# Looking up an expert's first overflow tile one expert ahead, for every expert, in a layer of two-loop mixture-of-experts on one core

## The chip, the cores and the metric

The kernel runs on one core of one Trainium2 chip. The metric is the device time of one execution in microseconds. An execution has TensorE (PE in the rows), VectorE (DVE), ScalarE (ACT), GpSimd (POOL) and SyncE (SP), which run side by side and meet by semaphores. Every engine takes its own instructions in the order of the program.

## The reference

With x of 1354 rows and 512 columns, and adj a sparse 1354 x 1354 matrix:

```python
x = x + (adj @ (layernorm(x) @ weight) + bias)
z = layernorm(x)
for _ in range(2):                       # LOOPS
    t = z * rsqrt(mean(z*z) + 1e-6) * norm_w
    combine = two of four groups by softmax, in each the better of its two experts   # [T, 8]
    h = silu(einsum('td,efd->tef', t, w1))          # 8 experts, F = 1024
    y = einsum('tef,edf->ted', h, w2)
    z = z + einsum('ted,te->td', y, combine)
x = x + z
```

Each token goes to two of eight experts, so an expert gets some 338 of 1354 tokens on average, but the number differs by expert.

## The kernel before

Tokens are handled in tiles of P = 128 rows, of which there are 11. Every float32 product is made of three float32r products (high by high, high by low, low by high), so weights and activations are split into a high part by ScalarE (`split_hi`, L498) and a low part by VectorE (`lo`, L862). The first 160 us are the graph convolution and the routing of the first loop.

Then come two loops (L) over eight experts (e), numbered through as k = 8L + e. For each expert M = 3 tiles of its tokens are always processed; what goes beyond 384 tokens is an overflow tile. The order of an expert on each engine is the order of its code:

- TensorE: the first layer, 8 blocks of 12 matmuls with 384 columns (L798 to L800); overflow tiles, if any; then the second layer, tile by tile, 24 matmuls of 512 columns each (L841 to L843). Behind the first of these tiles it transposes the first tokens of the next expert (`turn_x(k + 1, 0)`, L663 by way of `turn`), behind the second the other two. A transposition waits for VectorE's `scale` (L1076).
- VectorE: `take_y` of the last tile of the expert before; then for each of 8 blocks a low half of w2 (four of them), the search for the tokens of the next expert (`find`, three of them, L1097, with `found`), and the low half of the hidden block (`h_lo`); the copy of `slot_ov` (L1162) with a wait for its end; overflow tiles; then four low halves of w1 of the next expert with its three `scale` between them; `take_y` and `x_lo` for the first two tiles.
- ScalarE: silu of the blocks, high halves of w2, w1 and the transposed tokens.
- GpSimd: issues all indirect DMAs, in one software queue: three gathers of rows of z into `xin`, three of the weights `wsel`, overflow tiles, then for each tile the add of the result to z for the next loop (first loop only) and to `out`. Each add to out waits until the add before has landed.
- SyncE: issues the loads of w1, w2 and the counts, each after VectorE has used up what lay in the buffer.

How many overflow tiles an expert has is known only at run time. `tables` (L976) writes, for each loop, the running number of the first overflow tile after each expert. The helper `overflow` (L278) reads the end number into a register of each engine and enters a loop over the tiles from `start` to `end` only if there are any; `first_overflow` (L288) waits for the table and reads the first number at the start of each loop. All semaphores of the overflow tile count by this running number g, which starts at 1.

In the loop of an overflow tile (`over`), VectorE counts which tokens belong to it (L1166), fills the indices `idx_ov` and `idx_out_ov`, and GpSimd gathers the rows `xin_ov` and the weights `wsel_ov` (on `s_ox`); VectorE scales them (L1177, `s_os`), TensorE transposes them (L805), and then the tile goes through both layers (L814 to L816 with 128 columns, L823 to L825) and its result `y_ov` is added by GpSimd, which reports the end of the tile on `s_oend`. For indices beyond the tokens of an expert the gather takes rows of a pad.

```python
pe.wait_ge(s_os, g)                      # L804, first lines of TensorE's over(g)
turn(xt_ps[:, 0, :], xin_ov[:, 0:D], s_ot)
pe.wait_ge(s_oxl, g)
```

## Time and profile before

| | us |
|---|---|
| median of 3 runs | 855.9 (855.1 to 855.96) |
| the profiled execution | 857.25 |
| its span, first to last instruction | 855.4 |
| TensorE busy | 768.0 (90%), 3851 matmuls |
| VectorE busy | 527.1 (62%) |
| ScalarE busy | 341.9 (40%) |
| GpSimd busy | 243.2 (28%) |
| mean granted TensorE clock | 0.918 of full speed |
| bytes read and written by DMA | 104.13 MB and 30.35 MB, 157 GB/s |
| chain that ended last | TensorE 76%, VectorE 12%, issue 4%, DMA 3% |

The chain is followed back from the last instruction to what released each step; its shares tell which engine's work sets the end. A busy share alone does not. The granted clock is 1.00 at 2.4 GHz and 0.50 at 1.2 GHz. "Idle before" in a timeline row is the bracket at its end: how long the engine had waited and for what.

### The profile page before, as it was taken

The numbers are of one execution on the slowest core, as the hardware profiler recorded it, in microseconds if no ns is written. First come the engines' busy times: TensorE is split into PE (matmuls) and PEld (weight loads), VectorE is DVE, ScalarE is ACT, GpSimd is POOL, SyncE is SP. The second block draws the span as 40 slices with busy tenths as digits, with TensorE's granted clock in tenths as the row PEclk, the third lists the DMA queues.
The fourth block names the chain that finished last, engine by engine and source line by source line (L and its number), as shares of the span: only waits on it lengthen the run. The fifth ranks groups of instructions, "written<-read, shape, count | busy, mean of one in ns | idle before, by whom it ended". The sixth has DMA issues, their size and how long they took to land.

```text
span 855.4 us, 10784 instructions
## 1 busy us (share of the span) xinstructions
PE 768.0 (90%) x3851; PEld 679.6 (79%) x3851; DVE 527.1 (62%) x956; ACT 341.9 (40%) x602; POOL 243.2 (28%) x177
## 2 busy tenths in 40 slices
PE   5999999369999999999995957999993999999995
PEld 4778788268989989889894946798993989889894
DVE  6846875558668677686653254776864147686641
ACT  4424433424445436444362432444541225444350
POOL 0000000105374463644625010515433012432502
PEclk9999999669999999999998556999996599999998
DMA  7755465617887977879758311856672045666213
GB/s 240 148 192 197 173 212 181 220 58 241 187 184 214 211 204 178 191 237 194 174 149 172 125 32 57 250 142 161 194 185 88 2 122 146 182 207 168 52 26 37
DMA packets 56669, 135.51 MB, mean 158 GB/s; under 512 B 13888, under 2 KB 13888, under 8 KB 56592
## 3 DMA queue, kind: packets, MB, share of 16 engines
q1 hardware_dynamic: 40592, 102.27, 35.3%
q0 software_dynamic: 16000, 32.23, 22.7%
q8 instruction: 46, 0.75, 0.4%
q14 instruction: 31, 0.25, 0.1%
HBM read 104.13 MB, written 30.35 MB: 157 GB/s over the span
## 4 chain that ended last, share of the span: by engine, by line
PE 76%; DVE 12%; issue 4%; DMA 3%; ACT 2%; DVEq 1%; POOL 1%; POOLq 0%; ACTq 0%
PE h_ps L798 10%; PE h_ps L800 10%; PE h_ps L799 10%; PE y_ps L843 8%; PE y_ps L841 8%; PE y_ps L842 8%; PE xt_ps L663 4%; DVE W L863 4%; PE y_ps L668 4%; PE y_ps L670 4%; PE y_ps L669 4%; PE h_ps L695 2%; DMA xin<-z_rows,idx 2%; DVE hT L863 1%; DVE xin L1076 1%
## 5 line engine op out<-in xcount | busy, mean ns | idle before, releaser
L798 PE MATMUL h_ps<-area,W 128*128 128x384 f32 x512 | 173.5, 339 | 2.9 <-issue 2.9
L799 PE MATMUL h_ps<-area,W 128*128 128x384 f32 x512 | 173.2, 338 | 0.0
L800 PE MATMUL h_ps<-area,W 128*128 128x384 f32 x512 | 173.0, 338 | 0.0
L863 DVE TENSOR_TENSOR W<-raw,W 128x1024 fp32r<-128x1024 f32 (+1 forms) x132 | 156.9, 1203 | 19.2 <-ACT W L499 19.2
L499 ACT CAST W<-raw 128x1024 fp32r<-128x1024 f32 (+1 forms) x132 | 130.1, 1035 | 80.9 <-PE y_ps L843 78.9
L424 POOL DMA_INDIRECT xin<-z_rows,idx x48 | 61.1, 1274 | 338.0 <-DVE idx L918 328.0
L841 PE MATMUL y_ps<-W,hT 128*128 128x512 f32 x384 | 152.0, 396 | 2.0 <-issue 2.0
L843 PE MATMUL y_ps<-W,hT 128*128 128x512 f32 x384 | 150.2, 391 | 0.0
L842 PE MATMUL y_ps<-W,hT 128*128 128x512 f32 x384 | 149.8, 390 | 0.0
L428 POOL DMA_INDIRECT out<-y_out,idx_out x48 | 78.1, 1628 | 131.2 <-DMA out<-y_out,idx_out 80.7
L563 ACT ACTIVATE tmp<-h_ps 128x384 f32<-128x384 f32 x128 | 63.0, 492 | 120.8 <-PE h_ps L800 120.2
L863 DVE TENSOR_TENSOR hT<-tmp,hT 128x384 fp32r<-128x384 f32 x128 | 71.2, 557 | 59.4 <-ACT hT L564 59.2
L798 PEld LDWEIGHTS h_ps<-area,W 128*128 128x128 f32 x512 | 97.7, 191 | 4.2 <-issue 3.6
L799 PEld LDWEIGHTS h_ps<-area,W 128*128 128x128 f32 x512 | 97.7, 191 | 0.5
L800 PEld LDWEIGHTS h_ps<-area,W 128*128 128x128 f32 x512 | 97.7, 191 | 0.0
L1111 DVE TENSOR_SCALAR y_out<-y_ps,wsel 128x512 f32<-128x512 f32 x48 | 35.9, 748 | 95.9 <-PE y_ps L843 95.8
L842 PEld LDWEIGHTS y_ps<-W,hT 128*128 128x128 f32 x384 | 72.2, 188 | 16.3 <-issue 2.2
L843 PEld LDWEIGHTS y_ps<-W,hT 128*128 128x128 f32 x384 | 72.1, 188 | 15.4
L841 PEld LDWEIGHTS y_ps<-W,hT 128*128 128x128 f32 x384 | 72.2, 188 | 13.8
L499 ACT CAST area<-xt_ps 128x512 fp32r<-128x512 f32 x49 | 27.4, 588 | 134.7 <-PE xt_ps L663 134.7
L424 POOL DMA_INDIRECT wsel<-combine,idx x48 | 57.2, 1191 | 66.5 <-DMA combine<-wts 52.5
L1097 DVE TENSOR_SCALAR_CACHE_REDUCE junk<-cb,slot_f 128x1408 f16<-128x1408 f16 x42 | 70.3, 1673 | 0.0
(163 smaller groups left out, 984.9 us busy)
## 6 DMA issues: line engine op xcount, KB each, us to landing
raw<-w SPq DMA_DIRECT2D x128, 512.0 KB, 5.3
raw<-adj_t SPq DMA_DIRECT2D x11, 704.0 KB, 4.3
z_rows<-zbuf SPq DMA_DIRECT2D x22, 256.5 KB, 3.5
cb<-counts SPq DMA_DIRECT2D x16, 352.0 KB, 5.7
raw<-x SPq DMA_DIRECT2D x11, 256.0 KB, 3.1
half<-x SPq DMA_DIRECT2D x11, 256.0 KB, 2.6
out<-half SPq DMA_DIRECT2D x11, 256.0 KB, 3.9
hT<-z_rows SPq DMA_DIRECT2D x11, 256.0 KB, 5.8
```

The source lines that it names most:

```text
L424: pool.indirect_dma_start(dst, None, rows, bass.IndirectOffsetOnAxis(ap=index, axis=0)).then_inc(ready, 16)
L428: pool.indirect_dma_start(rows, bass.IndirectOffsetOnAxis(ap=index, axis=0), src, None, compute_op=ALU.add).then_inc(ready, 16)
L499: act.copy(dst, src).then_inc(ready, 1)
L563: act.activation(tmp[:, fb % 2, :], h_ps[:, fb % 3, 0:MT], ACT.Silu)
L798: pe.matmul(dst, w1_part(0, kd, fb), xT[0][:, kd, :], start=(kd == 0), stop=False)
L799: pe.matmul(dst, w1_part(0, kd, fb), xT[1][:, kd, :], start=False, stop=False)
L800: mm = pe.matmul(dst, w1_part(1, kd, fb), xT[0][:, kd, :], start=False, stop=(kd == KD - 1))
L841: pe.matmul(dst, ah, w2_part(0, kf), start=(kf == 0), stop=False)
L842: pe.matmul(dst, ah, w2_part(1, kf), start=False, stop=False)
L843: mm = pe.matmul(dst, al, w2_part(0, kf), start=False, stop=(kf == KF - 1))
L863: dve.tensor_tensor(dst, src, hi.bitcast(F32), ALU.subtract).then_inc(ready, 1)
L1097: ins = dve.tensor_scalar(junk[:, t, :], cb[:, k % E % 3, :], slot_f[:, t:t + 1], 0.0, ALU.is_le, ALU.add, accum_out=cnt[:, 0, t:t + 1])
```

## The change

The search, the gathers and the scaling of an expert's first overflow tile leave the loop that only experts with such a tile enter. `find_over`, `gather_over` and `scale_over` do them for every expert, one expert ahead; for the first expert of a loop they stand at its own place. In the loop, behind a tile, the same three steps are made for the tile that may follow. `first_overflow` goes: `start` is 1 at first and is carried on, and `overflow` waits for the table. The counts that TensorE and VectorE wait for are shifted by the number of look-aheads (`g + k`).

```diff
         def overflow(eng, L, e, start, tile):
+            if e == 0:
+                eng.wait_ge(s_table, L + 1)
             end = eng.value_load(table[L][0:1, e + 1:e + 2], min_val=1, max_val=1 + LOOPS * E * OVER)
...
-        def first_overflow(eng, L):
-            eng.wait_ge(s_table, L + 1)
-            return eng.value_load(table[L][0:1, 0:1], min_val=1, max_val=1 + LOOPS * E * OVER)
...
@@ GpSimd
+            def gather_over(L, k, start):
+                pool.wait_ge(s_oi, start + k)
+                pool.sem_inc(s_begun)
+                gather(xin_ov[:], zg[L], idx_ov[:, 0:1], s_ox)
+                gather(wsel_ov[:], wt[L], idx_ov[:, 0:1], s_ox)
+
+            start = 1
             for L in range(LOOPS):
...
-                start = first_overflow(pool, L)
                 for e in range(E):
...                  (the six gathers for expert k + 1)
+                    if e == 0:
+                        gather_over(L, k, start)
...
                     def over(g):
-                        pool.wait_ge(s_oi, g)
-                        pool.sem_inc(s_begun)
-                        gather(xin_ov[:], zg[L], idx_ov[:, 0:1], s_ox)
-                        gather(wsel_ov[:], wt[L], idx_ov[:, 0:1], s_ox)
                         pool.wait_ge(s_oyt, g)
...                      (the adds of the tile, and the waits for them)
                         pool.nop().then_inc(s_oend, 1)
+                        gather_over(L, k + 1, g)
...
                         add(out, idx_out[:, k % 3, t:t + 1], y_out[:, t, 0:D], s_oadd)
+                        if t == 0 and e + 1 < E:
+                            gather_over(L, k + 1, start)
@@ ScalarE and TensorE
-                    if e == 0:
-                        start = first_overflow(act, L)
...
                     def over(g):
-                        pe.wait_ge(s_os, g)
+                        pe.wait_ge(s_os, g + k)
@@ VectorE
+            def find_over(k, start):
+                dve.wait_ge(s_oend, start)
+                step(dve.tensor_scalar(junk[:, 0, :], cb[:, k % E % 3, :], slot_f[:, M:M + 1], 0.0, ALU.is_le, ALU.add,
+                                       accum_out=cnt_ov[:]))
+                step(dve.scalar_tensor_tensor(out=spill_ov[:], in0=cnt_ov[:], scalar=float(TOK),
+                                              in1=slot_f[:, M:M + 1], op0=ALU.is_ge, op1=ALU.mult))
+                step(dve.tensor_tensor(idx_ov[:], cnt_ov[:], spill_ov[:], ALU.add))
+                dve.tensor_scalar(slot_ov[:], slot_f[:, M:M + 1], float(P), None, ALU.add)
+                dve.tensor_scalar(idx_out_ov[:], idx_ov[:], pad_row[:, 0:1], None, ALU.min).then_inc(s_oi, 1)
+
+            def scale_over(k, start):
+                dve.wait_ge(s_ox, start * 32 + k * 32)
+                dve.scalar_tensor_tensor(out=xin_ov[:, 0:D], in0=xin_ov[:, 0:D], scalar=xin_ov[:, D:D + 1],
+                                         in1=w_norm[:], op0=ALU.mult, op1=ALU.mult).then_inc(s_os, 1)
...
                     if e > 0:
                         take_y(k - 1, M - 1)
+                        scale_over(k, start)
                     for fb in range(KF):
...
                     if e == 0:
                         wait_counts(k)
-                        start = first_overflow(dve, L)
-                    step(dve.tensor_copy(slot_ov[:], slot_f[:, M:M + 1]))
+                        find_over(k, start)
+                    if e == 0:
+                        scale_over(k, start)
...
                     def over(g):
-                        (find, wait for s_ox, scale: as before for tile g)
                         dve.wait_ge(s_oxh, g)
...                      (both layers' low halves, y_ov)
+                        dve.wait_ge(s_oend, g + 1)
+                        (find for the tile after g, as before, on s_oi)
+                        scale_over(k + 1, g)
                     start = overflow(dve, L, e, start, over)
...                  (w1_lo, scale)
                     take_y(k, 0)
                     if more:
                         x_lo(k + 1, 0)
+                        find_over(k + 1, start)
                     take_y(k, 1)
```

## Rows read from the trace of the kernel before

**Rows 1.** The list of TensorE's waits: who for whom, us in total, times, longest.
```profile
PE xt_ps L663 <- DVE xin L1076: 18.9, 7, 6.9
```

**Rows 2.** TensorE's timeline, 646 to 704 us: start, duration, engine, line, operation, names, shapes.
```profile
646.98 0.34 PE L800 MATMUL h_ps<-area,W 128*128 128x384 f32 x1
...
659.55 1.12 PE L663 MATMUL xt_ps<-ident,xin_ov 128*128 128x128 f32 x4 [12.23 <-DVE xin_ov L1177]
...
662.06 0.47 PE L814 MATMUL h_ps<-area,W 128*128 128x128 f32 x1 [1.40 <-DVE area L863]
...
682.60 0.73 PE L823 MATMUL xt_ps<-W,area 128*128 128x512 f32 x1
...
695.85 0.60 PE L663 MATMUL xt_ps<-ident,xin 128*128 128x128 f32 x4
```

**Rows 3.** VectorE's timeline, 640 to 735 us.
```profile
649.80 1.68 DVE L1166 TENSOR_SCALAR_CACHE_REDUCE junk<-cb,slot_ov 128x1408 f16<-128x1408 f16 x1 [0.92 <-DVE slot_ov L1162]
...
651.97 0.21 DVE L1175 TENSOR_SCALAR idx_out_ov<-idx_ov,pad_row 128x1 uint32<-128x1 uint32 x1
...
658.74 0.75 DVE L1177 SCALAR_TENSOR_TENSOR xin_ov<-xin_ov,w_norm 128x512 f32<-128x512 f32 x1 [6.56 <-DMA wsel_ov<-combine,idx_ov]
...
690.60 0.75 DVE L1186 TENSOR_SCALAR y_ov<-xt_ps,wsel_ov 128x512 f32<-128x512 f32 x1 [6.99 <-PE xt_ps L825]
...
693.53 0.75 DVE L1076 SCALAR_TENSOR_TENSOR xin<-xin,w_norm 128x512 f32<-128x512 f32 x1
```

**Rows 4.** GpSimd's timeline, 620 to 740 us.
```profile
656.22 0.94 POOL L424 DMA_INDIRECT wsel_ov<-combine,idx_ov  x1 [0.30 <-issue]
...
692.18 1.79 POOL L428 DMA_INDIRECT out<-y_ov,idx_out_ov  x1 [35.02 <-DVE y_ov L1186]
...
701.72 1.58 POOL L428 DMA_INDIRECT out<-y_out,idx_out  x1 [7.74 <-issue]
```

**Rows 5.** Stretches: length, each engine's busy time (count), granted clock, DMA share, GB/s.
```profile
648.00:659.40 11.40, 0.00 (x0) 0.00 (x0) 3.57 (x9) 0.22 (x1) 7.03 (x8) 0.58 0.37 94
...
670.00:680.00 10.00, 10.00 (x49) 10.00 (x49) 1.17 (x4) 1.78 (x8) 0.00 (x0) 0.50 0.01 2
...
680.00:690.00 10.00, 10.00 (x37) 8.46 (x37) 0.58 (x2) 4.66 (x8) 0.00 (x0) 0.63 0.00 1
```

**Rows 6.** TensorE's timeline, 239 to 242 us, expert 1 of the first loop.
```profile
239.89 0.39 PE L843 MATMUL y_ps<-W,hT 128*128 128x512 f32 x1
...
240.39 0.66 PE L663 MATMUL xt_ps<-ident,xin 128*128 128x128 f32 x4
```

**Rows 7.** VectorE's timeline, 232 to 276 us, the same expert.
```profile
236.22 0.15 DVE L1162 COPY slot_ov<-slot_f 128x1 f32<-128x1 f32 x1
...
252.91 0.75 DVE L1111 TENSOR_SCALAR y_out<-y_ps,wsel 128x512 f32<-128x512 f32 x1 [4.02 <-PE y_ps L843]
...
255.91 0.56 DVE L863 TENSOR_TENSOR hT<-tmp,hT 128x384 fp32r<-128x384 f32 x1 [0.64 <-ACT hT L564]
```

**Rows 8.** The chain that ended last, at its end: start, us, what.
```profile
841.48 4.97 DMA out<-y_out,idx_out
```

**Rows 9.** Timelines of TensorE and GpSimd, first expert of the first loop.
```profile
205.64 0.44 PE L663 MATMUL xt_ps<-ident,xin 128*128 128x128 f32 x2 [0.68 <-DVE xin L1076]
...
207.85 0.95 POOL L424 DMA_INDIRECT wsel<-combine,idx  x1 [0.30 <-issue]
```

**Rows 10.** Timelines of TensorE and GpSimd, first expert of the second loop.
```profile
544.71 0.39 PE L841 MATMUL y_ps<-W,hT 128*128 128x512 f32 x1 [2.03 <-issue]
...
548.81 0.60 PE L663 MATMUL xt_ps<-ident,xin 128*128 128x128 f32 x4
...
547.97 1.42 POOL L424 DMA_INDIRECT wsel<-combine,idx  x1 [0.30 <-issue]
```

**Rows 11.** DMA issues, 244 to 259 us: tensors, count, median us to landing.
```profile
out<-y_out,idx_out POOLq DMA_INDIRECT x3, 5.7
```

**Rows 12.** GpSimd's timeline, 225 to 310 us.
```profile
246.80 1.59 POOL L428 DMA_INDIRECT out<-y_out,idx_out  x1 [0.30 <-issue]
```

More of the change, by code:

```diff
@@ L601, in _ @@
             root(n_tiles - 1, 1)
+            start = 1
             for L in range(LOOPS):
@@ L767, in turn_x @@
                 turn(xt_ps[:, t % 2, :], xin[:, t, 0:D], s_xt)
+            start = 1
             for L in range(LOOPS):
@@ L826, in over @@
                         mm.then_inc(s_oy, 1)
-                    if e == 0:
-                        start = first_overflow(pe, L)
                     start = overflow(pe, L, e, start, over)
@@ L1112, in take_y @@
                                   ALU.mult).then_inc(s_yt, 1)
+            def find_over(k, start):
[11 more added lines that the diff above has]
+                                         in1=w_norm[:], op0=ALU.mult, op1=ALU.mult).then_inc(s_os, 1)
+            start = 1
             for L in range(LOOPS):
@@ L1143, in _ @@
                     x_lo(first, t)
-                start = None
                 for e in range(E):
@@ L1160, in _ @@
                         wait_counts(k)
-                        start = first_overflow(dve, L)
-                    step(dve.tensor_copy(slot_ov[:], slot_f[:, M:M + 1]))
+                        find_over(k, start)
+                    if e == 0:
+                        scale_over(k, start)
                     def over(g):
-                        dve.wait_ge(s_oend, g)
+                        dve.wait_ge(s_oxh, g)
+                        lo(xT_ov[1], xt_ps[:, 0, :], xT_ov[0], s_oxl)
+                        for fb in range(KF):
+                            c = slice(fb * P, (fb + 1) * P)
+                            dve.wait_ge(s_osilu, g * KF + (fb + 1))
+                            lo(hT_ov[1][:, c], tmp[:, fb % 2, 0:P], hT_ov[0][:, c], s_ohl)
+                        dve.wait_ge(s_oy, g)
+                        dve.tensor_scalar(y_ov[:, 0:D], xt_ps[:, 1, :], wsel_ov[:, e:e + 1], None, ALU.mult
+                                          ).then_inc(s_oyt, 1)
+                        dve.wait_ge(s_oend, g + 1)
                         dve.tensor_scalar(junk[:, 0, :], cb[:, e % 3, :], slot_ov[:, 0:1], 0.0, ALU.is_le, ALU.add,
@@ L1175, in over @@
                         dve.tensor_scalar(idx_out_ov[:], idx_ov[:], pad_row[:, 0:1], None, ALU.min).then_inc(s_oi, 1)
-                        dve.wait_ge(s_ox, g * 32)
-                        dve.scalar_tensor_tensor(out=xin_ov[:, 0:D], in0=xin_ov[:, 0:D], scalar=xin_ov[:, D:D + 1],
-                                                 in1=w_norm[:], op0=ALU.mult, op1=ALU.mult).then_inc(s_os, 1)
-                        dve.wait_ge(s_oxh, g)
-                        lo(xT_ov[1], xt_ps[:, 0, :], xT_ov[0], s_oxl)
-                        for fb in range(KF):
-                            c = slice(fb * P, (fb + 1) * P)
-                            dve.wait_ge(s_osilu, g * KF + (fb + 1))
-                            lo(hT_ov[1][:, c], tmp[:, fb % 2, 0:P], hT_ov[0][:, c], s_ohl)
-                        dve.wait_ge(s_oy, g)
-                        dve.tensor_scalar(y_ov[:, 0:D], xt_ps[:, 1, :], wsel_ov[:, e:e + 1], None, ALU.mult
-                                          ).then_inc(s_oyt, 1)
+                        scale_over(k + 1, g)
                     start = overflow(dve, L, e, start, over)
```

## The prediction

> **What bounds the kernel now.** I read the page first: TensorE is busy 90% of the span and 76% of the chain that ended last is its own work. So a change counts only by what it does to TensorE's waits and clock. The list of TensorE's waits comes next. Its largest entry is the first transposition of an expert's tokens, L663, waiting for VectorE's scaling of them [rows 1]. Then come the stretches at an overflow tile, a fourth tile of 128 tokens. Only one expert in sixteen has one: expert 3 of the second loop, k = 11. Its rows show four things. TensorE issues its last first-layer matmul at 646.98 and the tile's transpositions at 659.55: 12.2 us idle [rows 2]. In that time VectorE finds the rows (649.80 to 652.18), GpSimd fetches them, VectorE scales them at 658.74 [rows 3, 4]. The clock falls in this gap, to 0.58 on average, and stays at 0.50, which is 1.2 GHz, through the tile's first layer [rows 5]. That layer takes 20.5 us (662.06 to 682.60): 96 matmuls at 0.213. Twenty microseconds of them did not raise the clock. The 512-column matmuls from 682.60 did: a mean of 0.63 over 680 to 690 puts the rise at 687.4, 4.8 us later [rows 2, 5]. After the tile VectorE goes straight on, and the next transposition, at 695.85, does not wait [rows 2].
>
> In an ordinary expert the first transposition has no cover. Matmuls are issued every 0.23 us, the last of the first output tile at 239.89, the transposition at 240.39, so it is 0.27 us late [rows 6]. It follows at once the scale, which follows two weight halves, a register read and the copy to slot_ov, whose end VectorE waits for at 236.22 [rows 7]. From that copy's start to the transposition is 4.17 us. VectorE is the second engine on the path at exactly the place where the change puts new waits.
>
> **The change part by part.** (a) *The stall at the tile.* The tile is ready when TensorE comes, so its transpositions follow the first layer at once. What is late next is the split of the transposed tile. VectorE came into the loop at 649.80 [rows 3], behind its last hT, the copy and the branch; without the copy (f) that is 649.55. Its half of the splitting is half of the 1.4 us that TensorE waited between 660.67 and 662.06 [rows 2]. So the tile's first matmul comes at about 650.4, against 662.06: a gain of 11.65. Its ends: 11.0, if entering the loop costs another 0.7, and 13.1, if only the transpositions (0.44) and the 1.4 us stood behind the first layer's end at 647.15.
>
> (b) *The clock in the tile.* TensorE still has a gap of some 3 us, from 647.3 to 650.4, with only four transpositions in it, and then 128-column matmuls. In the old gap the mean of 0.58 over 648.0 to 659.4 means 1.8 us at full speed, so the clock fell near 649.8, 2.6 us after the last matmul [rows 2, 5]. The new gap is as long as that, so I take the fall, and with it 1.2 GHz in the tile as before: gain nothing. The other end is 10.3 (half of 20.5) and 2.4 (half of the 4.8 us after 682.60), 12.7 us together.
>
> (c) *The look ahead inside the loop.* After the tile's result y_ov is taken, VectorE now waits in the loop for the tile's end, finds a fifth tile that does not exist, waits for its rows and scales them, before it touches the next expert's weights and tokens. From the end of y_ov (call it U; 691.35 before): GpSimd starts the add 0.83 later [rows 3, 4]; it lands 4.97 after that, as the last add of the kernel does in a quiet queue [rows 8]: U+5.8. Finding takes 2.4 (649.80 to 652.18): U+8.3 with the semaphores. GpSimd issues two gathers, 0.3 and then 1.25 later: the second at U+9.85. It lands 2.52 on, as 656.22 to 658.74: U+12.35. Scaling 0.75: U+13.1. Two weight halves and the scale of the next tokens take 2.95 (691.35 to 694.28 [rows 3]): the transposition goes at U+16.1. TensorE is there at U+4.5. So this costs 11.6, and a gap of that length drops the clock. Everything that stood behind VectorE waits with it: the weight loads on SP's queue too, but those have a whole expert of slack (about 35 us). The other end: an add under load kept GpSimd 9.5 us (692.18 to 701.72), 4.5 more, and its gathers could take 3.2 more (see e).
>
> (d) *The first expert of each loop.* Here nothing was looked up ahead. VectorE finds the tile after its last hT and then waits in line for the two gathers; behind it are four halves of w1, three scales and take_y, and TensorE waits for the first scale. First loop: the transposition stood at 205.64 and the copy's start 4.17 before it, so finding ends near 203.9, but GpSimd is issuing the six gathers of expert 1 until 208.80 [rows 9]. Then 0.3 + 1.25 + 2.52 gives 212.9, scaling 213.6, and the tail from there to the transposition is 4.17 less the copy and its wait (0.25), 3.9: 217.5 against 205.64, **+11.9**. Second loop: the first layer is through before 542.7 (544.71 less the idle of 2.03), so finding is over by 547, and GpSimd is busy until 549.39 [rows 10], landed 553.5, scaled 554.2, transposition at 558.1 against 548.81, **+9.3**. Both are gaps of over 9 us, so the clock falls. The low end is that no gather lands faster than 2.52. The high end is a landing of 5.7 [rows 11], 3.2 more in each.
>
> (e) *The fourteen other look-aheads, seven a loop.* Finding, 2.4 us and some 0.5 for its waits, stands between x_lo(k+1,0) and take_y(k,1). TensorE doesn't wait for that take_y, and VectorE had 4.0 us of idle before take_y(k,2) at 252.91 [rows 7], which covers the 3. GpSimd issues the two gathers behind the first add of out (246.80 to 248.39 [rows 12]), so the second goes at about 249.7. Its later adds move back by 2.5 us, into its idle time. In the second loop no z adds stand in front and the data is there in time. In the first loop: with the 5.7 us that the adds take there [rows 11] it lands at 255.4; take_y(k,2) ends at 253.7. The scale then pushes the first hT of the next expert from 255.91 [rows 7] to about 257.4, 1.5 us; three idles of 0.38 and one of 0.88 before the last hT take up 2.0 of that. So it costs nothing, with 0.5 us to spare. With a landing of 2.52 there is 3.7 to spare; with the 9.5 us seen under load it is 3.3 late, seven times, 23 us.
>
> The row for the adds (5.7) says that this queue is slow while adds are in it [rows 11]. The Trainium skill (DMA: Bandwidth & Descriptors, "Two DMAs through the same engine are not ordered") says that descriptors of one queue of one engine start in order. By that rule the gather can't overtake the two adds before it, and the sum stands as above; by the quiet row, 2.52, it is the same sum with more to spare.
>
> (f) *The copy to slot_ov goes out of the step between hT and the register read.* The transposition comes 0.27 earlier, then TensorE's own matmuls are the limit. Ten turns stand like this one; two more are later and wait on ScalarE. I take -2.5; ends 0 and -3.3 (twelve).
>
> (g) *The clock.* Each new long gap (two of d, one of c) is followed by 512-column matmuls at half speed for 4.8 us, as at 682.60 to 687.4: half of that, 2.4, is lost, three times 7.2.
>
> **Sum** over the profiled execution: -11.65 + 0 + 11.6 + 11.9 + 9.3 + 0 - 2.5 + 7.2 = **+25.9**. That makes a span of 881.3 from 855.4. The profiled execution took 857.25, 1.85 outside its span; the median of the runs is 855.9, so I set the sum on that: **881.8**.
>
> **Rivals.** *The tile runs at full speed.* The same, but the short gap of (b) does not drop the clock, and 12.7 us come off: 869.1. For it: a gap of 2.0 us at 542.7 in front of 544.71 [rows 10] left the stretches around it at 1.00. Against: the new gap is over 2.6, and the 128-column stream is the one that never raised it. 22%.
>
> *The first loop's gathers land late.* As in (e), from 6.2 us after issue on each further microsecond costs seven; at 8 us that is 1.8 x 7 = 12.6: 894.4. For it: weight loads and adds share the engines there. 12%.
>
> *The new waits are hidden: faster.* If another engine, not VectorE's scale, set the first transposition, then (c), (d) and (g) would be free, and -11.65 - 2.5 would stay: 841.8. It decides from a cover of 12 us between the scale and its transposition. The rows give a cover of -0.27 in ordinary experts and 1.6 after the tile (694.28 to 695.85). 4%.
>
> *The waits are longer.* Landings of 5.7 in (c) and (d) and a slow add, 3 x 3.2 + 4.5 = 14.1: 895.9. For it: these are the landings with loads under way; against: the loads that made them slow are themselves held back by VectorE's wait. 8%.
>
> *The two waits of (d) alone are hidden*, because the gathers there leave before GpSimd's other six: 21.2 and 4.8 come off, 855.8. The order of the code speaks against it. 3%.
>
> **How the numbers follow.** Forecast 51%, with a range of its own of 876 to 889. The range runs from the full-speed rival less 2 to the longer waits: 867 to 897, leaving out the faster and the level case and the far tail. A difference under 0.2%, 1.7 us, can't be told from none. Slower: 51 + 22 + 12 + 8 = 93%, less 1 for errors of several microseconds at once, 92%. Within 0.2%: 3%. Faster: 5%.
>
> **What the profile after will show.** The wait of TensorE for xin_ov falls from 12.2 to under 1. In its place three waits of L663 on VectorE's xin: about 12 (near 205), 9 to 10 (near 560) and 11 to 12 after the tile, each with the clock at 0.50 behind it. VectorE itself waits for wsel_ov three times 3 to 9 us, and once for the add of y_ov. GpSimd issues 34 gathers for the overflow tile instead of 2. The tile's first-layer matmuls are 0.213 apart if (b) holds, about 0.107 if the rival does. The first hT of the first loop's experts comes later without a gap in TensorE if (e) holds. Two transpositions near 205 and 549 that go on time would make the forecast wrong at its largest term.

## The result, and the profile after

The change makes the kernel slower: 879.4 us (median of 4 runs, 878.2 to 880.5) against 855.5 us, a ratio of 1.0276, interval 1.0259 to 1.0293. The forecast was 881.8, its range 867 to 897. The profiled execution of after took 880.45, its span is 878.6, 23.2 longer than the 855.4 before. The mean granted clock went from 0.918 to 0.909. (The 855.9 on which the forecast was set is the median of three runs of before; 855.5 is that of four.) Ratios and intervals leave out executions more than 1.5% above the fastest of their kernel, in three kernels below six of ten, three of ten and three of six, so that their ratios look better than the medians of all executions.

The list of waits after (who for whom, us in total, times, longest), against [rows 1]:

```profile
PE xt_ps L668 <- DVE xin L1080: 50.5, 7, 12.6
DVE xin_ov L1131 <- DMA wsel_ov<-combine,idx_ov: 28.6, 8, 8.8
DVE junk L1198 <- POOLq L488: 5.8, 1, 5.8
```

The first row is the one that was 18.9 in [rows 1]: it grew by 31.6. TensorE's wait for `xin_ov`, 12.2 in [rows 2], is no longer in the list. The two rows of VectorE say what VectorE does in the meantime. It waits for the two gathers of the look-ahead, which it did once before, for 6.6 us [rows 3]: now it does so eight times, three of them 8.82, 7.86 and 4.78 us long (21.5 together) and five, all in the first loop, of 0.28 to 2.63. And it waits once for GpSimd's report that the tile's add has landed; that row is new.

TensorE's timeline after, with the three transpositions that wait, the stretch at the tile, and one ordinary expert (start, duration, idle before in brackets):

```profile
216.36 1.12 PE L668 MATMUL xt_ps<-ident,xin 128*128 128x128 f32 x4 [12.57 <-DVE xin L1080]
...
253.09 0.60 PE L668 MATMUL xt_ps<-ident,xin 128*128 128x128 f32 x4
...
568.02 1.12 PE L668 MATMUL xt_ps<-ident,xin 128*128 128x128 f32 x4 [8.38 <-DVE xin L1080]
...
667.88 0.33 PE L806 MATMUL h_ps<-area,W 128*128 128x384 f32 x1
668.05 0.60 PE L668 MATMUL xt_ps<-ident,xin_ov 128*128 128x128 f32 x4
670.78 0.33 PE L820 MATMUL h_ps<-area,W 128*128 128x128 f32 x1 [2.13 <-DVE area L867]
670.95 0.28 PE L821 MATMUL h_ps<-area,W 128*128 128x128 f32 x1
671.06 0.28 PE L822 MATMUL h_ps<-area,W 128*128 128x128 f32 x1
...
671.73 0.42 PE L822 MATMUL h_ps<-area,W 128*128 128x128 f32 x1
671.95 0.42 PE L820 MATMUL h_ps<-area,W 128*128 128x128 f32 x1
...
690.51 0.74 PE L829 MATMUL xt_ps<-W,area 128*128 128x512 f32 x1
...
716.10 1.12 PE L668 MATMUL xt_ps<-ident,xin 128*128 128x128 f32 x4 [12.05 <-DVE xin L1080]
```

The reader is to see three things. The tile's transposition follows the last first-layer matmul at once, 668.05 behind 667.88; the 12.2 us are gone. The three rows with 12.57, 8.38 and 12.05 in brackets are the new stalls, and each of their transpositions lasts 1.12 instead of 0.60: the clock had fallen before it came (0.57 over the gap from 206.0 to 216.3). In the tile the starts are 0.11 apart at first and 0.213 from 671.73 on: the clock fell there after all. Stretches of after (columns as in [rows 5], the granted clock third from the end) say the same:

```profile
219.00:224.00 5.00, 5.00 (x19) 4.01 (x18) 4.36 (x10) 0.00 (x0) 2.85 (x2) 0.78 0.86 229
672.00:690.00 18.00, 18.00 (x86) 18.00 (x86) 2.04 (x7) 3.12 (x14) 2.93 (x3) 0.50 0.09 25
690.00:697.00 7.00, 7.00 (x22) 5.67 (x22) 0.29 (x1) 4.21 (x6) 0.00 (x0) 0.60 0.00 0
```

Where the time went can be read by a ledger between milestones, the starts of transpositions of an expert's tokens (L663 before, L668 after), in the timelines of both kernels. (The row to loop 2 holds six ordinary experts, the last expert of the first loop and the routing of the second.)

| from, to | before | after | difference |
|---|---|---|---|
| up to the third transposition of expert 0 (loop 1) | 177.47 | 176.97 | -0.5 |
| to the first transposition for expert 1 | 28.17 (to 205.64) | 39.39 (to 216.36) | +11.2 |
| to the next pair, slow clock | 5.97 (211.61) | 8.23 (224.59) | +2.3 |
| to the third transposition of expert 0, loop 2 | 308.08 (519.69) | 305.80 (530.39) | -2.3 |
| to the first transposition for expert 1 | 29.12 (548.81) | 37.63 (568.02) | +8.5 |
| to the next pair, slow clock | 5.92 (554.73) | 8.19 (576.21) | +2.3 |
| two ordinary experts | 69.40 (624.13) | 68.82 (645.03) | -0.6 |
| the expert with the tile | 71.72 (695.85) | 71.07 (716.10) | -0.65 |
| to the next pair, slow clock | 5.91 (701.76) | 7.57 (723.67) | +1.7 |
| three ordinary experts | 98.56 (800.32) | 97.86 (821.53) | -0.7 |
| to the end | 55.08 (855.4) | 57.07 (878.6) | +2.0 |

The differences make the 23.2 between the spans.

VectorE's timeline after, first expert of the first loop, then from the tile on:

```profile
203.12 0.20 DVE L1127 TENSOR_SCALAR idx_out_ov<-idx_ov,pad_row 128x1 uint32<-128x1 uint32 x1
212.15 0.75 DVE L1131 SCALAR_TENSOR_TENSOR xin_ov<-xin_ov,w_norm 128x512 f32<-128x512 f32 x1 [8.82 <-DMA wsel_ov<-combine,idx_ov]
213.28 2.36 DVE L867 TENSOR_TENSOR W<-raw,W 128x1024 fp32r<-128x1024 f32 x2 [0.38 <-issue]
215.56 0.74 DVE L1080 SCALAR_TENSOR_TENSOR xin<-xin,w_norm 128x512 f32<-128x512 f32 x1
...
564.07 0.75 DVE L1131 SCALAR_TENSOR_TENSOR xin_ov<-xin_ov,w_norm 128x512 f32<-128x512 f32 x1 [7.86 <-DMA wsel_ov<-combine,idx_ov]
...
698.64 0.75 DVE L1194 TENSOR_SCALAR y_ov<-xt_ps,wsel_ov 128x512 f32<-128x512 f32 x1 [7.12 <-PE xt_ps L831]
705.20 1.68 DVE L1198 TENSOR_SCALAR_CACHE_REDUCE junk<-cb,slot_ov 128x1408 f16<-128x1408 f16 x1 [5.80 <-POOLq L488]
...
707.37 0.21 DVE L1207 TENSOR_SCALAR idx_out_ov<-idx_ov,pad_row 128x1 uint32<-128x1 uint32 x1
712.36 0.75 DVE L1131 SCALAR_TENSOR_TENSOR xin_ov<-xin_ov,w_norm 128x512 f32<-128x512 f32 x1 [4.78 <-DMA wsel_ov<-combine,idx_ov]
713.03 2.35 DVE L867 TENSOR_TENSOR W<-raw,W 128x1024 fp32r<-128x1024 f32 x2
715.30 0.74 DVE L1080 SCALAR_TENSOR_TENSOR xin<-xin,w_norm 128x512 f32<-128x512 f32 x1
```

and GpSimd's at the same two places:

```profile
207.19 0.95 POOL L422 DMA_INDIRECT wsel<-combine,idx  x1 [0.30 <-issue]
208.44 0.95 POOL L422 DMA_INDIRECT xin_ov<-z_rows,idx_ov  x1 [0.30 <-issue]
209.70 0.95 POOL L422 DMA_INDIRECT wsel_ov<-combine,idx_ov  x1 [0.30 <-issue]
...
700.72 1.61 POOL L426 DMA_INDIRECT out<-y_ov,idx_out_ov  x1 [25.06 <-issue]
708.39 0.99 POOL L422 DMA_INDIRECT xin_ov<-z_rows,idx_ov  x1 [6.05 <-DVE idx_out_ov L1207]
709.68 0.95 POOL L422 DMA_INDIRECT wsel_ov<-combine,idx_ov  x1 [0.30 <-issue]
```

In the first place the indices are there at 203.32, but GpSimd is in its six gathers for the next expert, so the look-ahead's gathers leave at 208.44 and 209.70. They land 2.45 later; all that VectorE owes to the next expert, the weights and tokens of 213.28 and 215.56, stands behind them. In the second place it is the same line behind a fifth tile that does not exist.

### The profile page after: what moved, and what is told of

Read it like the earlier page. It is cut to its first block, busy times and chain, and to the rows that moved or that the text cites. A ratio compares the mean times of both kernels' runs of the same rounds, so it can differ in the third digit from the quotient of the medians.

```text
span 878.6 us, 10936 instructions
## 1 busy us (share of the span) xinstructions
PE 771.5 (88%) x3851; PEld 684.1 (78%) x3851; DVE 568.1 (65%) x1052; ACT 341.7 (39%) x602; POOL 271.1 (31%) x209
## 3 DMA queue, kind: packets, MB, share of 16 engines
q0 software_dynamic: 17792, 36.50, 24.3%
## 4 chain that ended last, share of the span: by engine, by line
PE 71%; DVE 10%; issue 8%; DMA 6%; POOL 2%; ACT 1%; POOLq 0%; DVEq 0%; ACTq 0%
PE h_ps L804 9%; PE h_ps L806 8%; PE h_ps L805 8%; PE y_ps L847 8%; PE y_ps L846 8%; PE y_ps L845 8%; PE y_ps L673 4%; PE xt_ps L668 4%; PE y_ps L675 4%; PE y_ps L674 4%; DMA xin<-z_rows,idx 2%; PE h_ps L700 2%; DVE W L867 2%; DMA out<-y_out,idx_out 2%; POOL xin L422 1%
## 5 line engine op out<-in xcount | busy, mean ns | idle before, releaser
L422 POOL DMA_INDIRECT xin<-z_rows,idx x48 | 57.5, 1198 | 330.6 <-DVE idx L922 313.0
L845 PE MATMUL y_ps<-W,hT 128*128 128x512 f32 x384 | 154.3, 402 | 1.5 <-issue 1.5
L847 PE MATMUL y_ps<-W,hT 128*128 128x512 f32 x384 | 152.2, 396 | 0.0
L846 PE MATMUL y_ps<-W,hT 128*128 128x512 f32 x384 | 152.1, 396 | 0.0
L426 POOL DMA_INDIRECT out<-y_out,idx_out x48 | 81.0, 1687 | 108.9 <-DVE y_out L1115 53.5
L845 PEld LDWEIGHTS y_ps<-W,hT 128*128 128x128 f32 x384 | 73.8, 192 | 16.2 <-issue 1.9
L847 PEld LDWEIGHTS y_ps<-W,hT 128*128 128x128 f32 x384 | 73.2, 191 | 15.6
L846 PEld LDWEIGHTS y_ps<-W,hT 128*128 128x128 f32 x384 | 73.4, 191 | 14.4
L668 PE MATMUL xt_ps<-ident,xin 128*128 128x128 f32 x192 | 31.3, 303 | 56.9 <-DVE xin L1080 50.5
```

What stands on the lines that cost most here:

```text
L422: pool.indirect_dma_start(dst, None, rows, bass.IndirectOffsetOnAxis(ap=index, axis=0)).then_inc(ready, 16)
L426: pool.indirect_dma_start(rows, bass.IndirectOffsetOnAxis(ap=index, axis=0), src, None, compute_op=ALU.add).then_inc(ready, 16)
L668: m = pe.transpose(dst[:, k * P:(k + 1) * P], src[:, k * P:(k + 1) * P], ident[:])
L845: pe.matmul(dst, ah, w2_part(0, kf), start=(kf == 0), stop=False)
L846: pe.matmul(dst, ah, w2_part(1, kf), start=False, stop=False)
L847: mm = pe.matmul(dst, al, w2_part(0, kf), start=False, stop=(kf == KF - 1))
```

## The experiments

The theory: what costs is not the look-ahead but two places of it, VectorE's wait in front of TensorE's next transposition (d), and the look-ahead behind the tile (c); the rest is free or gains. Rivals: that the fourteen other look-aheads, the longer code or the fuller queue carry part of it; and, for the gain that is left, that the tile could run at full clock.

**Only the first expert's scaling later.** In after, `scale_over` of expert 0 stands behind `take_y(k, 0)` instead of ahead of the weight halves.

```diff
                     if e == 0:
                         wait_counts(k)
                         find_over(k, start)
-                    if e == 0:
-                        scale_over(k, start)
...
                     take_y(k, 0)
+                    if e == 0:
+                        scale_over(k, start)
                     if more:
                         x_lo(k + 1, 0)
```

> The changed kernel, but in the first expert of each loop scale_over, and with it the wait for the two gathers, stands behind take_y(k,0) instead of ahead of the overflow loop (expert 0 has no such tile with these inputs, so nothing needs it earlier). Theory: the loss at the loop starts is VectorE's wait standing in front of the scale that TensorE needs. Then the two segments give back 11.2 + 2.3 and 8.5 + 2.3 us (stall and slow clock), 24.3 in all: about 855 us, ratio to the kernel before about 1.00, and the first transpositions wait under 1 us. Rival: the loss comes from GpSimd's and the DMA queue's extra load at that place, which stays: then under 5 us come back and it stays near 875.

Measured: 865.7 (10 runs, 852.0 to 870.6), 13.7 below after and 1.2% above before. The ten lie in two groups, four at 852.0 to 857.7 and six at 865.4 to 870.6. The ratio is 0.9996, interval 0.9965 to 1.0026. The rival, that under 5 us come back, falls; the forecast of 855 is missed by the median. With both waits of (d) and their clock gone altogether, the ledger would give 879.4 - 11.2 - 8.5 - 4.6 = 855.1. TensorE's timeline shows where the rest is:

```profile
206.15 0.66 PE L668 MATMUL xt_ps<-ident,xin 128*128 128x128 f32 x4 [2.83 <-DVE xin L1080]
...
216.71 1.09 PE L668 MATMUL xt_ps<-ident,xin 128*128 128x128 f32 x4 [4.00 <-DVE area L867]
```

The first transposition waits 2.83, where under 1 was expected. Counted from the third transposition of expert 0 (175.69) it comes after 30.5 us, against 28.2 before and 39.4 in after: the search, which this kernel leaves ahead of the weight halves, still costs some 2.3 there. The third now waits 4.0 us. It writes where the first one's result lay, and that is free only after `x_lo(k + 1, 0)`, which in this kernel stands behind the wait for the gathers. A wait was moved past one instruction that TensorE needs and stopped ahead of the next. From the third transposition of expert 0 to the first for expert 2, TensorE takes 71.4 and 68.2 us in the two loops; after takes 76.1 and 74.3, before 62.9 and 63.7. So the move gave back 10.8 us and left 13.

That this profiled execution (857.2) is level with before all the same has another cause. In it the tile ran at full clock, behind the same wait of 2.1 us as in after:

```profile
656.30 0.60 PE L668 MATMUL xt_ps<-ident,xin_ov 128*128 128x128 f32 x4
659.03 0.33 PE L820 MATMUL h_ps<-area,W 128*128 128x128 f32 x1 [2.13 <-DVE area L867]
...
671.93 0.39 PE L829 MATMUL xt_ps<-W,area 128*128 128x512 f32 x1
```

```profile
665.00:670.00 5.00, 5.00 (x46) 5.00 (x46) 1.17 (x4) 1.43 (x7) 0.00 (x0) 1.00 0.02 5
```

From the tile's transposition to the next one is 24.6 us without the wait behind the tile (36.83 - 12.20), against 36.0 in after (48.05 - 12.05): 11.4 us for the tile's clock alone. That is also about the distance of the two groups, whose mean clocks are 0.927 to 0.935 and 0.913 to 0.921. So the groups are probably the tile at either clock; no trace of an execution of the upper group was kept, so that is not shown.

**Only the look-ahead behind the tile left out.** From VectorE's loop the wait for `s_oend`, the search and `scale_over`, from GpSimd's `gather_over(L, k + 1, g)`; the counts become constants.

```diff
@@ GpSimd, over(g)
                         pool.nop().then_inc(s_oend, 1)
-                        gather_over(L, k + 1, g)
@@ VectorE, over(g)
-                        dve.wait_ge(s_oend, g + 1)
...
-                        scale_over(k + 1, g)
@@ TensorE, over(g)
-                        pe.wait_ge(s_os, g + k)
+                        pe.wait_ge(s_os, k + 1)
```

> The changed kernel without the search, gathers and scaling inside the overflow loop (the counts that the engines wait for then go by the expert alone; right as long as no expert has two overflow tiles, as with these inputs). Theory: VectorE's wait behind y_ov costs 12.1 us of stall and 1.7 of slow clock: 13.8 less than the changed kernel, about 865.6, and TensorE has no gap behind the tile. Rival: TensorE would wait there anyway, for the next weights or for its tokens: then the gap stays above 5 us and the time above 872.

Measured: 864.3 (863.7 to 866.0), ratio to before 1.0101, interval 1.0075 to 1.0126. That is 15.2 below after. In its trace the expert with the tile takes 58.87 (645.43 to 704.30) where after takes 71.07, and the next pair comes 5.90 behind instead of 7.57: 13.9 of the 15.2. Term (c), with its share of (g), is shown; the other 1.3 were not placed.

**Both.**

> Both edits of the two kernels above together. Theory: the three waits are separate and add up, and what is left is the gain: the tile's stall (11 us) and the copy (3.4 us). About 841 us, 0.983 of the kernel before. Rival: parts of the waits share one cause (GpSimd's queue), and the sum is smaller than 24.3 + 13.8: above 846.

Measured: 848.9 (10 runs, 838.5 to 856.2), ratio 0.9858, interval 0.9818 to 0.9899. The median is 0.992 of before. Again there are two groups, four at 838.5 to 841.5 (mean clock 0.936 to 0.940) and six at 848.7 to 856.2 (0.922 to 0.927). The profiled execution, 854.9, has its tile at 0.50. Its third transpositions wait 2.09 and 4.32, and from the third transposition of expert 0 to the first for expert 2 it takes 70.0 and 69.4 us, again some 13 more than without (d) (63.6 and 62.8 in the kernel without (c) and (d) below). The fast group stands where two clean removals would stand, 841, but by these numbers not for that reason: 13 us of (d) are left in, and the 11.4 of a tile at full clock would hide them. This left open whether (d) is the whole cost at the first experts, because here it was only moved. So a later kernel has none.

**The copy to `slot_ov` alone**, in the kernel before, moved from behind the last hidden block to behind `take_y` of the expert before.

```diff
                     if e > 0:
                         take_y(k - 1, M - 1)
+                    step(dve.tensor_copy(slot_ov[:], slot_f[:, M:M + 1]))
...
-                    step(dve.tensor_copy(slot_ov[:], slot_f[:, M:M + 1]))
```

> The kernel before with one line moved: the copy to slot_ov and the wait for its end stand at the start of an expert on VectorE instead of behind its last hT. Theory: each ordinary expert becomes 0.3 us shorter as the first transposition waits no more: -3.2 to -3.5 us, about 852.2. Rival: the shorter experts of the changed kernel come from another place (first_overflow, the moved scale of the tile): then no difference, 855.5.

Measured: 853.1 (10 runs, 852.1 to 856.5), ratio 0.9976, interval 0.9962 to 0.999: 2.5 us by the medians, 0.9 to 3.3 by the interval. Six ordinary experts of the first loop take 172.17 (241.36 to 413.53) against 173.99 before and 172.12 in after. So this one instruction is all that after gains in an ordinary expert, 0.3 us each.

**No look-ahead for the first expert of a loop.** After without `find_over`, `gather_over` and `scale_over` at e = 0; the counts are shifted to fit. The look-ahead behind the tile stays.

> The changed kernel without any look-ahead for the first expert of a loop: its search, two gathers and scaling are gone, the counts are lowered to match (with these inputs expert 0 has no overflow tile, so nothing is missing). Theory: the two waits at the loop starts cost 24.3 us with their slow clock, and with nothing left behind to wait for they come back whole: about 855, and no transposition of expert 1 waits over 1 us, neither the first nor the third. In the kernel of e1 the third transposition waited 3 to 4 us for x_lo, which the moved wait had pushed back. Rival: the loss is GpSimd's load, spread over all experts: then it stays above 865.

Measured: 852.0 (850.4 to 854.6), ratio 0.9952, interval 0.9932 to 0.9971. It is 27.4 below after by the medians and 25.9 by the profiled executions, where the ledger's (d) and its clock are 24.3. The transposition of the first loop stands at 206.10 with a wait of 0.67, as in [rows 9], the second loop's comes at 545.55 without one, and the tile's is still 11.53 late.

**Neither: no look-ahead at e = 0, none behind the tile.**

> As e5, and also without the search, gathers and scaling inside the overflow loop (no expert has two such tiles with these inputs). Theory: -24.3 and -13.8 add up, and what is left is the tile's stall (-11) and the copy (-3.4), with the tile still at 1.2 GHz: about 841, steadier from run to run than e3. Rival: the parts overlap: 845 or more.

Measured: 839.7 (838.3 to 841.0 and one of 826.9), 0.981 of before by the medians. The ratio is 0.9756, interval 0.9705 to 0.9808; it rests on three executions, the 826.9 among them. TensorE's waits for `xin` are back at what they were in [rows 1], less 0.9, and the fourteen look-aheads are all still there:

```profile
PE xt_ps L665 <- DVE xin L1077: 18.0, 5, 6.8
```

So (c) and (d) with their clock are the whole of the loss, 39.7 us of medians where the ledger has 12.2 + 1.7 + 24.3 = 38.2, and 16 us of gain stand behind them: the tile's stall and the copy. The tile still runs at half clock, by the stretches of this kernel:

```profile
647.00:650.00 3.00, 3.00 (x18) 3.00 (x17) 0.29 (x1) 0.45 (x2) 2.39 (x3) 0.55 0.64 176
650.00:660.00 10.00, 10.00 (x48) 10.00 (x49) 1.17 (x4) 1.78 (x8) 1.00 (x2) 0.50 0.02 3
```

The one execution of 826.9 had a mean clock of 0.944 against 0.926 to 0.930 in the others. It is 12.8 us below the median, close to the 11.4 of a tile at full clock, but no trace of it was kept.

**The gap in front of the tile filled.** The same kernel with nine matmuls of 512 columns whose result nobody reads.

```diff
                         turn(xt_ps[:, 0, :], xin_ov[:, 0:D], s_ot)
+                        for j in range(9):
+                            pe.matmul(lg_ps[:], w1_part(0, 0, 0), W1[:, 0, 0:512], start=True, stop=True)
                         pe.wait_ge(s_oxl, g)
```

> As e6, and in the tile's loop TensorE issues nine matmuls of 512 columns into an unused bank between the tile's transpositions and its first matmul, where it has a gap of 2.1 us; their result is not used. Theory: the gap of some 3 us is what drops the clock, and the stream of 128 columns keeps it once it is up: the tile's matmuls stand 0.11 apart, not 0.213, and 10 + 2.4 us come off: about 829. Rival: the 128-column stream lets the clock fall by itself: the time is that of e6 within 2 us, and the spacing goes to 0.213 within a few microseconds.

Measured: 830.3 (829.5 to 833.2), ratio 0.9712, interval 0.9694 to 0.973: 9.3 us below the kernel without them. TensorE's timeline and the stretches:

```profile
643.56 0.60 PE L665 MATMUL xt_ps<-ident,xin_ov 128*128 128x128 f32 x4
643.91 2.30 PE L810 MATMUL lg_ps<-W 128*128 128x512 f32 x9
646.30 0.33 PE L819 MATMUL h_ps<-area,W 128*128 128x128 f32 x1
```

```profile
647.00:650.00 3.00, 3.00 (x29) 3.00 (x29) 0.58 (x2) 0.89 (x4) 2.21 (x3) 1.00 0.56 168
650.00:657.00 7.00, 7.00 (x65) 7.00 (x64) 1.47 (x6) 2.23 (x10) 0.94 (x1) 1.00 0.04 5
```

Twenty-nine matmuls stand in the stretch that held eighteen. The tile's first matmul comes no later than without the fillers (2.74 behind the transposition in both), the clock stays at 1.00 through the 128-column stream, and 0.50 does not appear in the tile. From the tile's transposition to the next is 24.5 us against 35.85, so 11.4 are gained there; two ordinary experts far ahead of the tile take 1.5 and 1.1 more than without the fillers, and the medians differ by 9.3. The tile's matmuls do not drop the clock by their shape: they held it here, and in the kept execution of the kernel with only the first expert's scaling moved. Without fillers the tile's first matmul waits 2.13 to 2.15 us for `s_oxl` in seven kept traces of this case, and the clock fell at the start of the stream in six of them.

**A third gather in each look-ahead.** The kernel without (c) and (d), with one more gather of 128 rows ahead of the other two.

```diff
+                gather(half_flat[:, 0:D + 1], zg[L], idx_ov[:, 0:1], s_ox)
                 gather(xin_ov[:], zg[L], idx_ov[:, 0:1], s_ox)
                 gather(wsel_ov[:], wt[L], idx_ov[:, 0:1], s_ox)
```

> As e6, and each look-ahead makes one more gather of the 128 rows, into unused memory, ahead of the two that VectorE waits for; so these land 1.3 us or more later. Theory: in the first loop VectorE's slack behind the landing was 0.2 to 0.5 us, so each of its seven look-aheads now costs about 1 to 2 us, 7 to 14 in all; in the second loop, with no adds to z, there is slack and nothing is lost: about 848 to 855. Rival: there is more cover than I worked out and it stays at the time of e6.

Measured: 840.1 (837.3 to 841.0), ratio 0.9809, interval 0.9788 to 0.983: no cost against 839.7, so the 7 to 14 us that were expected did not come. VectorE waits longer for the rows, and gives it back. Its timeline in the first loop:

```profile
256.75 0.75 DVE L1131 SCALAR_TENSOR_TENSOR xin_ov<-xin_ov,w_norm 128x512 f32<-128x512 f32 x1 [1.60 <-DMA wsel_ov<-combine,idx_ov]
...
258.55 0.55 DVE L867 TENSOR_TENSOR hT<-tmp,hT 128x384 fp32r<-128x384 f32 x1
...
271.96 0.56 DVE L867 TENSOR_TENSOR hT<-tmp,hT 128x384 fp32r<-128x384 f32 x1 [0.88 <-ACT hT L570]
```

The scale comes 1.2 later than without the third gather (255.58 there), the first hidden block too (257.38 there), and the last one still waits 0.88 for ScalarE, the same as in the kernel before. But this is not later than what after had. Counted from the expert's first transposition, the scale starts after 14.85 us here (241.90 to 256.75), after 14.07 without the third gather, and after 15.85 in after (253.09 to 268.94). There VectorE has no idle behind the scale until the last hidden block:

```profile
268.94 0.75 DVE L1131 SCALAR_TENSOR_TENSOR xin_ov<-xin_ov,w_norm 128x512 f32<-128x512 f32 x1 [2.63 <-DMA wsel_ov<-combine,idx_ov]
...
283.13 0.56 DVE L867 TENSOR_TENSOR hT<-tmp,hT 128x384 fp32r<-128x384 f32 x1 [0.17 <-ACT hT L570]
```

So the tightest look-ahead of after used nearly all its slack, 0.17 us were left, and this experiment did not test what lies beyond.

**Versions that serve every routing.** The last four kernels had no code for a tile of expert 0, three of them none for a second tile either. Here experts 1 to 7 of a loop look their first tile up ahead; every other tile is found, fetched and scaled inside the loop as in the kernel before.

```diff
@@ VectorE, over(g, start)
+                        if e == 0:
+                            search(g)
+                        else:
+                            with dve.If(g > start):
+                                search(g)
+                            with dve.Else():
+                                dve.wait_ge(s_os1, k - L)
...
+                                dve.nop().then_inc(s_os, 1)
                         dve.wait_ge(s_oxh, g)
```

> Serves any routing: experts 1 to 7 of a loop have their first tile looked up ahead; a tile of expert 0, and any tile after an expert's first, is found, fetched and scaled inside the loop as in the kernel before. With this data its work is that of the kernel with constant counts and no look-ahead for the first expert (839.7), plus one branch more in the single tile and the copy to slot_ov once a loop. If the extra branch is short, 840 (838 to 842), and the tile runs at half clock in most executions. The rival is that branches in the tile's code make the gap in front of its first matmul longer and cost TensorE a fetch of code: then 842 to 846.

Measured: 842.9 (840.5 to 844.9), ratio 0.9826, interval 0.9795 to 0.9857. The rival has it: VectorE's last hidden block and its branch now stand ahead of the tile's transposition, by TensorE's timeline, and the expert with the tile takes 67.4 us (612.68 to 680.12) against 65.15 (614.50 to 679.65) in the simpler kernel.

```profile
644.06 0.66 PE L681 MATMUL xt_ps<-ident,xin_ov 128*128 128x128 f32 x4 [2.29 <-DVEq L1222]
```

With nine fillers:

> The same with nine 512-column matmuls of unused result between the tile's transpositions and its first layer. If the clock holds as it did in the kernel with the filled gap (830.3), this gives 830 to 832. If the extra branch makes VectorE's half of the split later than the nine matmuls cover, the clock falls in some executions and the time lies between 830 and 841.

Measured: 834.8 (833.1 to 835.9), ratio 0.973, interval 0.9702 to 0.9758. With four, which take 1.2 us of the gap:

> The same with four such matmuls, 0.9 us of the 2.1 us gap. If what matters is only that the gap gets shorter, the clock holds and the time is that of the nine, 830 to 832. If the stretch has to be filled, the clock falls as without fillers, 840. In between, executions would split between the two times.

Measured: 830.0 (828.0 to 832.2), ratio 0.9677, interval 0.9648 to 0.9706. This is the version that beats both kernels, 26.8 us below the kernel before on the same chip (856.8 there), and by its code it serves what that kernel serves. All runs had the one routing with a single overflow tile, so its other branches never ran. Four fillers hold the clock as well as nine. TensorE's timeline with nine:

```profile
646.23 3.42 PE L826 MATMUL lg_ps<-W 128*128 128x512 f32 x9
649.44 0.31 PE L835 MATMUL h_ps<-area,W 128*128 128x128 f32 x1
```

and with four:

```profile
644.52 1.18 PE L826 MATMUL lg_ps<-W 128*128 128x512 f32 x4
646.17 0.33 PE L835 MATMUL h_ps<-area,W 128*128 128x128 f32 x1 [0.47 <-DVE area L882]
```

The nine took 3.42 instead of 2.30, because the clock fell during them (0.65 over 646.2 to 649.4) after the 2.29 us of waiting ahead of the transposition. It was back at full speed from about 650.5, where without fillers it stayed at 0.50 to the end of the layer (646.12 to 666.66), and the tile's expert takes 2.0 us longer than with four (25.8 against 23.8 from the tile's transposition to the next). Most of the rest of the 4.8 us between the two medians stands in two ordinary experts, 1.6 and 1.1 longer than with four, in which TensorE's second layer starts 1.40 and 0.90 late. The other kernel with nine fillers has the same two, the ones with four or none have neither; what makes them was not tried.

## Why the prediction was right, and where it was not

The total was right, and so was the mechanism of its largest terms: new waits of VectorE in front of TensorE's next transposition at the first experts and behind the tile, free look-aheads elsewhere. The steps one by one:

**(a) and (b), the tile.** From TensorE's last first-layer matmul to the tile's first is 2.90 us after (667.88 to 670.78) and was 15.08 [rows 2]: 12.2 gained for 11.65 predicted. What is late next is VectorE's half of the split, as said. The clock fell, as forecast, but 0.95 us into the stream instead of ahead of it: the layer took 19.7 instead of 20.5. All four executions of after lie within 2.2 us, at mean clocks of 0.909 and 0.910, so it fell in each. That is the step nearest to a miss, and in part luck: the reason given was that the new gap is as long as the one behind which the clock fell before, yet the same gap left the clock at 1.00 in the kept execution of the kernel with only the first expert's scaling moved. So the rival of a tile at full speed, given 22%, does happen unaided, for 11.4 us of its 12.7, and 1.2 us of fillers make it regular.

**(c), behind the tile.** The chain came as it was added up. Counted from the end of `y_ov` (699.39), the search started at 5.8 (predicted: tile's end known at 5.8), its result stood at 8.2 (8.3), the second gather went at 10.3 (9.85), the rows were there at 13.0 (12.35), the transposition went at 16.7 (16.1). The wait was 12.05. The experiment that leaves it out gave 15.2 back.

**(d), the first experts.** +11.2 and +8.5 for +11.9 and +9.3; the second wait, 8.38, is below the 9 to 10 that was forecast. The landing was right (2.45 and 2.61 from issue to scale for 2.52, which the prediction took as the least). The mis-sized term is the tail behind the scale, taken as 3.9 from the copy's distance to the transposition: it measured 3.46 in the first loop (212.90 to 216.36) and 3.20 in the second (564.82 to 568.02).

**(e), the other look-aheads.** Free, as predicted, and the last hidden block of the next expert absorbed what was late. The slack of about 0.5 us was right in kind: the tightest one had 0.17 left, with the gathers issued 9.3 us behind the expert's first transposition (253.09 to 262.42) and landed 5.2 us after the second's issue. The late-gather rival, which starts at 6.2 us from issue, falls with landings of 3.5 to 5.2 where VectorE waited for them in the first loop; what a later landing costs was not reached by the third gather either.

**(f), the copy.** Predicted -2.5. The ledger's rows that hold the ordinary experts are 3.6 shorter in after (2.3, 0.6 and 0.7), and the experts that were thought to wait on ScalarE gained too: from 309.84 to 344.92 before is 35.08 us, and from 321.93 to 356.36 after is 34.43. The kernel with the copy alone moved gained 2.5 by the medians and 0.9 to 3.3 by the interval. So the timelines speak for the upper end of the range, and the times alone cannot tell it from the 2.5.

**(g), the clock behind the stalls.** 2.3, 2.3 and 1.7, together 6.2, for three times 2.4. The first two came as said; the third, behind the tile, was over-sized.

**Not foreseen.** The end is 2.0 us longer. From the issue of the last add to the end of the span it is 9.7 us in after (868.92 to 878.6) and 8.2 before (847.20 to 855.4). The kernel that only moves the copy has 8.2. The other kernels have 9.4 to 9.95, except the one with the third gather, which has as much look-ahead code and 8.7. So it comes with the look-ahead, but not always; what makes it was not tried.

The errors of -1.5 (d), -1.1 (f), -1.0 (g), -0.6 (a, c) and -0.5 ahead of the loops, against +2.0 at the end, make the difference between +25.9 and +23.2. So the total is somewhat better than its terms, since the terms that were too dear and the unforeseen end have opposite signs.

The other rivals: hidden waits fell with the first row of the waits after; the longer waits fell with 2.45, 2.61 and 2.68 from issue to scale; gathers that leave ahead of GpSimd's other six fell with its timeline.

## What to carry to other kernels

A look-ahead is free only where the engine that waits for its result has nothing behind that wait that the bounding engine needs soon. Fourteen look-aheads here had that slack, one of them with 0.17 us left, and cost nothing that the runs show; three had not and cost 40 us with their clock, against 16 gained. So a step moved ahead is placed by what stands behind its wait, and a wait that is moved later is checked against the next thing TensorE needs, not only against the one it was in front of. Where one short gap stands in front of a long stream of small matmuls, the gap's price can be the clock of the whole stream, and work of no use in it can be worth several times its own length. And a profile is of one execution: the first experiment's is level with the kernel before because its tile ran at full clock, while the median is 1.2% above.

## What the runs showed of the hardware

The clock can be held by matmuls without use: with 2.1 us between the tile's transpositions and its first matmul it fell to 1.2 GHz in six of seven kept traces and stayed there, in after through 18.8 of the 19.7 us of 128-column matmuls; with nine 512-column matmuls in that gap in one kernel, and four in another, it stayed at 2.4 GHz and the same stream ran 0.11 us apart from end to end. So the stream that never raised the clock [rows 2, 5] is enough to keep it.

Near such a gap the same program has more than one time. In one kept trace of the seven, that of the kernel with only the first scaling moved, the clock stayed at 1.00 through the tile, and the tile's stretch was 11.4 us shorter; the ten executions of that kernel lie in two groups about as far apart. The Trainium skill (TensorE: Matmul & The Clock Gate, "What's actually happening") says of the rise that one kernel has a different number of matmuls at the low clock from run to run. The groups here fit that kind of spread, on the side of the fall, but no two traces of one kernel were kept to show it. Where the clock falls differs too: in the kernel with (d) moved and (c) left out, it had fallen ahead of the third transposition that waited 2.09 us (it lasted 1.09), and fell only some 0.9 us behind the start of the one that waited 4.32 (0.63).
